# Gate and up kept in two PSUM banks each, scaled when read; other openings and one-hots in a graph and feed-forward kernel

## What was changed

Each quantised weight row has one scale per 128 inputs. The kernel after divides the rows by the even blocks' scales: even blocks hold -1, 0 and 1 and have no rest, odd blocks hold the quotient of two scales. Inputs are taken in two pairs of blocks, each in a bank of its own, and the banks are scaled and added when they are read. The second bank of up is the first of gate. The second convolution gets its first 32 chunks by products (as block B does), the first convolution 340 instead of 320, with its arrivals counted by four. The first convolution's one-hots compare bf16 differences in pairs. In block D the placing of tokens is split over several places, and the last two groups' writes and the first expert's weights are moved.

```diff
-M = 80
+M = 85
+MC = 8
 ...
-def build(nc, dve, b, c0, t, firsts, dstT, ids, onehot, msg, mstage, ready, msg_ready):
+def build(nc, dve, n, b, c0, t, firsts, dstT, numbers, rel, onehot, msg, mstage, related, ready, msg_ready):
 ...
+    nc.vector.tensor_scalar(rel, dstT[:, at], firsts[:, ds(t, 1)], None, ALU.subtract).then_inc(related, 1)
     nc.vector.tensor_copy(mstage[:], msg[:, at, :])
-    nc.vector.scalar_tensor_tensor(onehot[:], bc(ids.unsqueeze(1), (P, U, P)), firsts[:, ds(t, 1)],
-                                   bc(dstT[:, at].unsqueeze(2), (P, U, P)), ALU.add, ALU.is_equal).then_inc(ready, 1)
+    full = (P, U // 2, P, 2)
+    dve.wait_ge(related, n + 1)
+    nc.vector.tensor_tensor(onehot[:], bc(numbers.unsqueeze(1), full), bc(rel.rearrange("p (g j) -> p g j", j=2).unsqueeze(2), full),
+                            ALU.is_equal).then_inc(ready, 1)
 ...
-            last = nc.tensor.matmul(acc, onehot[:, k, :], mstage[:, k, :], start=False, stop=False)
+            last = nc.tensor.matmul(acc, onehot[:, k // 2, :, k % 2], mstage[:, k, :], start=False, stop=False)
 ...
-                gather_units(nc, pool, hid1_rows, srcT, msg, landed, s["msg"], 4 * M // V)
+                gather_units(nc, pool, hid1_rows, srcT, msg, landed, s["msg"], 4 * M // VS, VS)
 ...
-                gather_units(nc, pool, hid2_rows, srcT, msg, landed, s["msg"])
+                gather_units(nc, pool, hid2_rows, srcT, msg, landed, s["msg"], 4 * MC // V)
 ...   # block C, TensorE: opening
+                pe.wait_ge(s["parts"], 1)
+                for g in range(MC):
+                    products(g)             # 24 matmuls each, as in block B
 ...   # block C, ScalarE and VectorE: opening
+                for g in range(MC):
+                    low(g)                  # one-hots by Abs and Relu
 ...
+                for g in range(MC):
+                    select(g)               # four masked products and one reduction
+                dve.wait_ge(s["reduced"], MC)
+                dve.sem_inc(s["msg"], 4 * MC // VS)
 ...   # TensorE: a step
-                    terms = [(w, v, c) for c in range(DK) for w, v in ((hi, x_hi), (hi, x_lo), (lo, x_hi))]
+                    a, b = 2 * e, 2 * e + 1
+                    terms = ((hi[:, a, :], x_hi[:, a, :]), (hi[:, a, :], x_lo[:, a, :]), (hi[:, b, :], x_hi[:, b, :]),
+                             (hi[:, b, :], x_lo[:, b, :]), (lo[:, e, :], x_hi[:, b, :]))
 ...
-                    wait_alone(pe, s["silu"], steps_before(i, g, f) + 1, s["fence_pe"])
-                    hidden(pG, i, g, f, 0).then_inc(s["gate_ps"], 1)
+                    wait_alone(pe, s["up_b"], step + 1, s["fence_pe"])
+                    hidden(pG[0], g, f, 0, 0).then_inc(s["gate_ps"], 1)
+                    wait_alone(pe, s["gate_b"], step + 1, s["fence_pe"])
+                    hidden(pG[1], g, f, 0, 1).then_inc(s["gate_ps"], 1)
 ...
-                    hidden(pU, i, g, f, 1).then_inc(s["up_ps"], 1)
+                    wait_alone(pe, s["up_a"], step + 1, s["fence_pe"])
+                    hidden(pU[0], g, f, 1, 0).then_inc(s["up_ps"], 1)
+                    wait_alone(pe, s["gate_a"], step + 1, s["fence_pe"])
+                    hidden(pU[1], g, f, 1, 1).then_inc(s["up_ps"], 1)
 ...   # ScalarE: gate, up
+                    act.wait_ge(s["gate_ps"], 2 * step + 1)
+                    nc.scalar.activation(gate_sum[:, 0:n], pG[0][:, 0:n], ACT.Identity, scale=wscale[:, f, 0:1]).then_inc(s["gate_a"], 1)
                     act.wait_ge(s["h_lo"], step + 1)
-                    act.wait_ge(s["gate_ps"], step + 1)
-                    nc.scalar.activation(sil[:, 0:n], pG[:, 0:n], ACT.Silu).then_inc(s["silu"], 1)
+                    act.wait_ge(s["gate_b"], step + 2)
+                    nc.scalar.activation(sil[:, 0:n], gate_sum[:, 0:n], ACT.Silu).then_inc(s["silu"], 1)
 ...
+                    act.wait_ge(s["up_ps"], 2 * step + 2)
+                    nc.scalar.activation(up_sum[:, 0:n], pU[1][:, 0:n], ACT.Identity, scale=wscale[:, FB + f, 1:2]).then_inc(s["up_b"], 1)
 ...   # VectorE: gate, up
+                    nc.vector.scalar_tensor_tensor(gate_sum[:, 0:n], pG[1][:, 0:n], wscale[:, f, 1:2], gate_sum[:, 0:n],
+                                                   ALU.mult, ALU.add).then_inc(s["gate_b"], 1)
 ...
+                    dve.wait_ge(s["up_b"], step + 2)
+                    nc.vector.scalar_tensor_tensor(up_sum[:, 0:n], pU[0][:, 0:n], wscale[:, FB + f, 0:1], up_sum[:, 0:n],
+                                                   ALU.mult, ALU.add).then_inc(s["up_a"], 1)
+                    dve.wait_ge(s["up_a"], step + 2)
                     dve.wait_ge(s["silu"], step + 2)
-                    dve.wait_ge(s["up_ps"], step + 1)
-                    nc.vector.tensor_tensor(sil[:, 0:n], pU[:, 0:n], sil[:, 0:n], ALU.mult).then_inc(s["hmul"], 1)
+                    nc.vector.tensor_tensor(sil[:, 0:n], up_sum[:, 0:n], sil[:, 0:n], ALU.mult).then_inc(s["hmul"], 1)
 ...   # block D: order of the placing, over the tiles of a group
-                    (1, 0): (("place", 0),),
-                    (1, 1): (("finish", 0), ("fill", 0)), (2, 0): (("finish", 1), ("filled", 0)),
-                    (2, 1): (("finish", 2),), (3, 1): (("finish", 3),),
+                    (1, 0): (("token", 0),),
+                    (1, 1): (("place", 0),),
+                    (2, 0): (("map", 0),),
+                    (2, 1): (("finish", 0), ("fill", 0)), (3, 0): (("finish", 1), ("filled", 0)),
+                    (3, 1): (("finish", 2),), (4, 0): (("finish", 3),),
 ...   # block D, SyncE: the last two groups' writes
+                for k in range(G):
+                    finish(G - 2, k)
                 place(G - 1, None)
-                for i in range(G - 2, G):
-                    for k in range(G):
-                        finish(i, k)
+                sp.wait_ge(er_in[0][ET - 1], 16)
+                for k in range(G):
+                    finish(G - 1, k)
```

More of the change, by code:

```diff
@@ L46 @@
 HT = -(-NT // 2)
-assert 4 * M * P <= E and 4 * M % V == 0 and M % MB == 0 and 4 * MB == U
+assert 4 * M * P <= E and 4 * M % VS == 0 and M % MB == 0 and 4 * MB == U
+MC = 8
+assert 4 * MC % V == 0 and MC <= M
 CN = CQ + NT + 1
@@ L109, in wait_alone, with gather_units @@
     eng.sem_inc(fence, 1)
-def gather_units(nc, pool, table, srcT, msg, landed, msg_ready, first=0):
+def gather_units(nc, pool, table, srcT, msg, landed, msg_ready, first=0, size=V):
     def arrived(u):
[L115 to L119, removed]
+        pool.wait_ge(landed[(u - first) % 2], ((u - first) // 2 + 1) * size * 16)
+        pool.sem_inc(msg_ready, size // VS)
+    units = C // size
+    for u in range(first, units):
+        for c in range(u * size, (u + 1) * size):
             nc.gpsimd.indirect_dma_start(msg[:, c, :], None, table,
-                                         bass.IndirectOffsetOnAxis(ap=srcT[:, c:c + 1], axis=0)).then_inc(landed[u % 2], 16)
+                                         bass.IndirectOffsetOnAxis(ap=srcT[:, c:c + 1], axis=0)).then_inc(landed[(u - first) % 2], 16)
         if u > first:
             arrived(u - 1)
-    arrived(CV - 1)
+    arrived(units - 1)
 UNITS = 1024
@@ L738, in program @@
         ffn = whole.enter_context(ExitStack())
-        wgu = [sb(ffn, f"wgu_{n}", [P, 2 * FB, DK, P], F32R) for n in ("hi", "lo")]
+        wgu_hi = sb(ffn, "wgu_hi", [P, 2 * FB, DK, P], F32R)
+        wgu_lo = sb(ffn, "wgu_lo", [P, 2 * FB, DK // 2, P], F32R)
+        wscale = sb(ffn, "wscale", [P, 2 * FB, DK // 2], F32)
         onehot = sb(ffn, "onehot", [P, U, P], BF16)
@@ L875, in quantize @@
                     own.step(nc.vector.tensor_tensor(q[0], q[0], q[1], ALU.subtract))
-                    nc.vector.tensor_tensor(q[0], q[0], bc(scale.unsqueeze(2), full), ALU.mult).then_inc(done, 1)
                 def wide(q):
-                    j = q % 2
+                    j, at = q % 2, q // 2 + q % 2 * FB
                     dve.wait_ge(w_in[j], (q // 2 + 1) * 16)
-                    quantize(wraw[:, j], [wq[:, j], under_q[:, 0:DK]], DK, s["wq"])
+                    quantize(wraw[:, j], [wq[:, j], under_q[:, 0:DK]], DK)
+                    even, odd = (sc[:, 0, 0:DK].rearrange("p (e b) -> p e b", b=2)[:, :, b] for b in range(2))
+                    own.step(nc.vector.tensor_copy(wscale[:, at, :], even))
+                    own.step(nc.vector.reciprocal(sc[:, 1, 0:DK // 2], even))
+                    own.step(nc.vector.tensor_mul(sc[:, 2, 0:DK // 2], odd, sc[:, 1, 0:DK // 2]))
+                    odd_blocks = wq[:, j].rearrange("p (e b) c -> p e b c", b=2)[:, :, 1, :]
+                    nc.vector.tensor_tensor(odd_blocks, odd_blocks, bc(sc[:, 2, 0:DK // 2].unsqueeze(2), (P, DK // 2, P)),
+                                            ALU.mult).then_inc(s["wq"], 1)
                     dve.wait_ge(s["wq"], q + 1)
@@ L999, in _ @@
                 own.step(nc.vector.tensor_copy(counts[:], v[5]))
```

(127 more changed lines are left out.)

71 lines of the change are left out of this document (36 added, 35 removed).

## The computation

```python
x = x + gcn(layernorm(x))        # 512 -> 8, segment sum, layernorm over 8, relu,
                                 # 8 -> 512, second segment sum, relu, times node_vec1
x = x + ffn(layernorm(x))        # gate, up: 512 -> 1408; down: silu(gate) * up -> 512
x = x + sage(layernorm(x))       # x + alpha * (mean over neighbours @ W.T + b)
x = x + moe(layernorm(x))        # top-1 of 16 experts with a capacity
# ffn weights, per row and group of 128 inputs:
#   scale = mean(|w|) + 1e-5 ;  wq = clip(round(w / scale), -1, 1) * scale
```

## The kernel as it stood

| what | value |
|---|---|
| time, median of 3 runs | 5499.92 us (5492.49 to 5504.17) |
| the profiled execution's own time | 5488.28 us |
| its span | 5486.6 us |
| busy: PE, DVE, ACT, POOL | 55%, 35%, 19%, 39% |
| indirect transfers, first / second convolution | 464 / 784 |
| first convolution's sums, about | 1200 to 1350 us |
| transfers of the second convolution, about | 1350 to 2400 us |
| dense feed-forward stretch, about | 2400 to 3700 us |

### One profiled run, no edit

The page is one execution under the profiler, slowest core; times in us unless marked ns, Lnnn a source line. Parts: engine busy times, 40 slices in busy tenths (PEclk is TensorE's granted clock), DMA queues, the critical chain, the costliest instruction groups (busy, mean ns, idle before and its releaser), DMA issues. The chain is left out here.

```text
span 5486.6 us, 57642 instructions
## 1 busy us (share of the span) xinstructions
PE 3040.5 (55%) x16329; PEld 2094.8 (38%) x16330; DVE 1943.2 (35%) x3572; ACT 1053.6 (19%) x1689; POOL 2160.9 (39%) x2187
## 2 busy tenths in 40 slices
PE   7301115542001111139999999994666676676789
PEld 7200005541000100028777877881222332232367
DVE  9300008898001000005445444523223233232366
ACT  3200005530000000003233323321011111111244
POOL 0577760001777777740000000005555555454244
PEclk8555557875555555559999999996888787788789
DMA  3100001201000000003223222325555655555455
GB/s 101 25 9 8 8 8 44 80 27 25 4 3 3 3 7 7 3 17 96 92 83 98 88 88 87 102 88 160 168 168 159 178 168 165 172 166 156 135 184 155
DMA packets 237094, 458.21 MB, mean 84 GB/s; under 512 B 80956, under 2 KB 102700, under 8 KB 236866
## 3 DMA queue, kind: packets, MB, share of 16 engines
q0 software_dynamic: 112384, 235.97, 16.6%
q1 hardware_dynamic: 124482, 219.41, 12.6%
HBM read 388.49 MB, written 73.25 MB: 84 GB/s over the span
## 5 line engine op out<-in xcount | busy, mean ns | idle before, releaser
L1725 POOL DMA_INDIRECT rows<-xn_rows,srcT x784 | 743.5, 948 | 672.7 <-DVEq L2188 443.8
L120 POOL DMA_INDIRECT msg_c<-hid_rows,srcT x784 | 812.0, 1036 | 258.6 <-issue 256.9
L1874 PE MATMUL pV<-rows,oh 128*128 x2240 | 657.6, 439 | 335.5 <-issue 307.3
L120 POOL DMA_INDIRECT msg_b<-hid_rows,srcT x464 | 471.3, 1016 | 152.2 <-issue 148.3
L1109 PE MATMUL pG<-parts,los 128*128 128x200 bf16 x1920 | 255.7, 289 | 492.9 <-issue 447.5
L1874 PEld LDWEIGHTS pV<-rows,oh 128*128 x2240 | 239.5, 108 | 737.0 <-issue 595.0
L1708 POOL IOTA bases<- 128x49 f32 x1 | 0.2, 183 | 1303.6 <-POOLq L339 1303.6
L1344 PE MATMUL acc<-wd,hT 128*128 128x512 f32 x1617 | 433.8, 411 | 130.1 <-issue 127.8
L1319 PE MATMUL pG<-xT,wgu_hi 128*128 128x512 f32 (+1 forms) x1232 | 376.4, 385 | 124.4 <-issue 81.4
L1319 PE MATMUL pU<-xT,wgu_hi 128*128 128x512 f32 (+1 forms) x1232 | 374.6, 384 | 123.1 <-issue 65.8
L1109 PEld LDWEIGHTS pG<-parts,los 128*128 128x128 bf16 x1920 | 200.5, 113 | 540.4 <-issue 477.0
(11 more groups left out here) (383 smaller groups left out, 4520.8 us busy)
## 6 DMA issues: line engine op xcount, KB each, us to landing
wd<-wd_rows SPq DMA_DIRECT2D x154, 512.0 KB
we<-in_L_ffn_expert_w SPq DMA_DIRECT2D x16, 1024.0 KB
msg_c<-hid_rows,srcT POOLq DMA_INDIRECT x784
x_rows<-xr SPq DMA_DIRECT2D x49, 256.0 KB, 3.8
xn_rows<-pair SPq DMA_DIRECT2D x49, 256.0 KB
rows<-xn_rows,srcT POOLq DMA_INDIRECT x784
res<-x_rows SPq DMA_DIRECT2D x49, 256.0 KB
x_rows<-agg SPq DMA_DIRECT2D x49, 256.0 KB
```

The costliest lines, as they stand in the source:

```text
L120: nc.gpsimd.indirect_dma_start(msg[:, c, :], None, table, bass.IndirectOffsetOnAxis(ap=srcT[:, c:c + 1], axis=0)).then_inc(landed[u % 2], 16)
L1725: nc.gpsimd.indirect_dma_start(rows[:, u % RING, c, :], None, xn2_rows, bass.IndirectOffsetOnAxis(ap=srcT[:, u * Q + c:u * Q + c + 1], axi ...
L1874: last = nc.tensor.matmul(pV[:, ds(to, 1), :].rearrange("p a d -> p (a d)"), oh[:, ds(to, 1), c, :].rearrange("p a d -> p (a d)"), rows[:, ...
```

## Forecast, written ahead of the run

Between the gathers TensorE or VectorE was taken to set the pace, while beside the gathers everything crawls. Terms of -55, -55, -7, -2 and -10 us summed to -129 us, giving 5370 us, range 5300 to 5450.

## On the chip

Slower: a run takes 1.2% more time than it did.

The kernel after takes 5562.09 us (median of 6 runs, 5559.05 to 5567.55) against 5497.15 us for the kernel before beside it: ratio 1.0118, 95% interval 1.0105 to 1.0131. It is 65 us slower; a gain of about 130 us was forecast.

| stretch | before, us | after, us | difference |
|---|---|---|---|
| start to the last sum of the first convolution | 1333.0 | 1317.3 | -16 |
| to the last gather of the second convolution | 1085.4 | 1041.3 | -44 |
| to the last down matmul of the feed-forward layer | 1287.9 | 1436.1 | +148 |
| to the last matmul of the third sum | 1459.7 | 1473.7 | +14 |
| to the first expert matmul | 84.4 | 69.5 | -15 |

What follows compares the result with a forecast made beforehand.

Steps and rivals of the forecast that it cites:

- Gate and up: Feed-forward steps: 616 matmuls fewer save 117 us, about half given back by added ScalarE and VectorE operations: -55 us.
- operations of about 0.69 us against a step of some 8 us: Feed-forward steps: sizes of one ScalarE or VectorE operation and of a step, from which about half was expected given back.
- The strongest way to slower: Feed-forward: ScalarE and VectorE alternation, not TensorE, sets each of 154 steps, adding 1.2 us: 5610 us; slower overall 0.06.
- First convolution's one-hots: First convolution, bound by VectorE: one-hots fall from 2878 to about 1551 ns, less 0.2 us, 49 times: -55 us.
- the term for the subtraction and its handoff: First convolution's one-hots: the new subtraction and its handoff take back 0.2 us, 49 times.
- Thirty-two gathers fewer in the second convolution: Second convolution: fewer gathers give 43 us, 192 new products displace feed-forward ones worth 36 us later: -7 us.
- Twenty gathers fewer in the first convolution: First convolution: fewer gathers give 27 us, against five more sets of products of about 5 us: -2 us.
- the third sum's end: End of the third sum: experts' rows are freed a little earlier, a guess of -10 us.

## Afterwards

### Why the prediction was wrong

The forecast was 5370 us, the time 5562.09 us: 65 us slower than the kernel before, where 130 us faster was said. **Main cause:** the new multiply-add on VectorE stands between gate's matmuls and silu, so silu, and the ScalarE work queued behind it, waits for whatever VectorE does first; a pass of the feed-forward layer has 22 steps (eleven for a group of four tiles, eleven for a group of three), and in five of them that is a 2.82 us one-hot of the second convolution, beside which ScalarE used to work. In the kernel before, with one VectorE copy of 8 columns (0.17 us) put in front of silu and nothing else changed, the time rose from 5474.64 to 5573.66 us, and 11.0 of the 12.3 us that a pass grew lay in those five steps; there the copy followed the VectorE work before it with at most 0.04 us idle, so it was not VectorE that had begun to wait. The work of the added operations comes on top: with the two multiply-adds cut to 8 columns the kernel after took 1.5%, 82 us, less.

- *Gate and up: 616 matmuls fewer are worth 117 us, half is given back by a longer alternation of ScalarE and VectorE, -55 us net.* This step failed, in its second half. With only the four matmuls of a step left out and the readings as before the kernel gained 1.42%, 78 us on 5497: less than 117, because in the five steps behind a one-hot TensorE did not set the pace even before (41.4 us of a pass, and 42.1 with fewer matmuls), and ten other steps gained only 2.8 us together. With the whole change except gate and up the kernel ran at 0.9902 of the kernel before, so gate and up with their new readings cost 2.2%, 119 us. Given back was thus not half of the forecast gain (62 us) but some 197 us (78 + 119). Silu's wait alone, without the added work, is worth 1.8% (99 us); the added work of the two multiply-adds 1.5% (82 us, by shrinking them to 8 columns). The two were measured on different kernels and need not add exactly; the two scalings on ScalarE, the bank shared by gate and up, and the lower clock behind the waits were not tried by themselves.
- *What the estimate left out.* It set operations of about 0.69 us against a step of some 8 us. That treats the steps as alike. Of a pass of 190.5 us, which grew by 17.6, the five steps behind a one-hot went from 41.4 to 58.4 us; steps 4 to 10, where fewer matmuls do save time, fell from 63.4 to 57.2 us; the other ten rose from 85.7 to 92.5 us. Part of the fall is not the matmuls' but time made up behind slow steps: with the copy in front of silu and no matmul saved, steps 4 to 10 fell by 2.4 us too.
- The Trainium skill, "PSUM — Partial Sum Buffer", section "Engine vs sequencer instructions", says that the queues of ScalarE and VectorE are strictly first in, first out. The traces agree: in a step of the kernel after, gate's second bank was summed by 2911.2 us, but the multiply-add began at 2916.8 us, behind the one-hot on VectorE, and silu stood 6.54 us.
- *The strongest way to slower was named (the alternation, not TensorE, sets every step and adds 1.2 us: 5610 us) but held unlikely.* That the alternation and not TensorE sets the pace was right for part of the steps; an equal price for each was not: the five steps behind a one-hot grew by 3.4 us each, steps 4 to 10 fell. There was a sign: in the kernel before TensorE already waited 28 us for the one-hots, 2500 to 3700 us.
- *First convolution's one-hots: 1551 ns each, -55 us.* The duration was right (1484 ns, from 2878); the gain was about half. The interval between them fell from 3.07 to 2.56 us only, 25 us over 48 intervals, since VectorE now waits for TensorE and for issue ahead of the new subtraction (33 us in all), and the subtraction itself takes 11 us. The step that failed is the term for the subtraction and its handoff, put at 0.2 us per tile: with the waits it measured 0.9 us. An engine that is 97% busy doesn't keep the whole saving if it then has to wait for others.
- *Thirty-two gathers fewer in the second convolution, -43 us, and as many feed-forward instructions displaced, +36 us.* This held. The stretch to the last gather was 44 us shorter; at that point the kernel before had done 5 feed-forward steps and the kernel after 1, and 4 steps of 8.6 us (1287.9 us over 149 steps) are 35 us.
- *Twenty gathers fewer in the first convolution against five more sets of products, -2 us; the third sum's end, -10 us.* The sums of the first convolution began 10 us later (1192.3 against 1182.0), but only because the first gather began 14 us later, which varies by as much between executions of unchanged code; from the first gather to the first sum's one-hot it was 4 us less (1001.6 against 1005.6). The gap between the third sum and the experts fell by 15 us, while the third sum took 14 us more and the experts 6 us more in the profiled pair of executions: about nothing together, and the third sum alone varies by more from kernel to kernel where its code is the same.
- Without gate and up the same change measured 47 us faster; the forecast for those terms was -74 us, too large by about the one-hots' missing part.

### What to carry to other kernels

Before an operation of another engine is put into a chain, read what stands ahead of it in that engine's order at each place of the loop, and what stands behind the waiting instruction: the cost is not its duration but the overlap that it ends. An engine that is half idle on average can still set the pace of the few steps where its long instructions lie, so a change to a chain is priced step by step, with the steps that hold a long instruction apart. A matmul saved is worth its time only in steps where TensorE is last to arrive.

### What the runs showed of the hardware that was not expected

**TensorE's clock fell with the waits.** In the kernel after, around a step with a one-hot (made from 2913.3 to 2916.1 us; start and end, length, busy time and instructions of TensorE's matmuls and weight loads, VectorE, ScalarE and GpSimd, granted clock, DMA share, GB/s):

```profile
2909.30:2912.90 3.60, 3.60 (x25) 3.35 (x23) 1.83 (x6) 1.08 (x2) 0.00 (x0) 1.00 0.84 230
2912.90:2916.20 3.30, 0.24 (x9) 0.10 (x10) 3.19 (x3) 0.00 (x0) 0.00 (x0) 0.88 0.37 146
2916.90:2921.10 4.20, 4.20 (x14) 3.30 (x11) 2.22 (x4) 2.33 (x4) 0.00 (x0) 0.50 0.00 0
```

TensorE ran at the full 2.4 GHz, stood 3 us waiting for the one-hot, and was then granted 0.50, the lower of its two levels, 1.2 GHz, for the next 4.2 us: nine down matmuls of 512 columns took 4.21 us, where nine in the kernel before took 2.31 us at 1.00. A wait of 3 us cost 1.9 us more behind it. With silu merely waiting for VectorE the dense stretch had 0.96 of the clock, with the whole change 0.93, with the rest of the change alone 0.99, and 0.98 before. How much of the loss is the clock and how much the waits was not separated.

**A comparison in pairs of bf16 ran at nearly twice the rate through a broadcast.** The first convolution's one-hot of 2560 elements took 2878 ns with float32 operands, where it also added the tile's offset, and 1484 ns with bf16 in pairs, a ratio of 1.94. The second convolution's one-hot, a plain comparison of float32 operands of the same size, took 2819 ns, so the offset isn't what made the difference. The Trainium skill, "VectorE: DVE Perf Modes", section "What auto-detection actually checks", says that VectorE takes its two-per-cycle mode if every tensor is 16-bit with step 1 or -1. The trace agrees: with a pair as the innermost dimension, and the broadcast outside it, the ratio was 1.94.

**Beside the gathers of the first two convolutions the other engines crawl.** From 1500 to 2000 us, with GpSimd gathering, TensorE got through 208 instructions before and 172 after, VectorE 47 and 47. In the kernel before, "issue" (no wait that the profile shows) is what 374 of TensorE's 435 us of idle time there are put down to, while VectorE's idle time is put down mostly to a DMA (255 us) and to ScalarE (101 us). GpSimd's transfers alone do not explain it: in the third sum, 4500 to 5000 us, GpSimd was busy for 252 of 500 us with such transfers and TensorE got through 1218 instructions. No run here was made to find out why.
